# A routed feed-forward stage: longer token rows, routed parts first, ranks in single banks, an earlier norm and a later first scatter

**Profile.** How to read it: one execution, slowest core, us unless ns; L and a number is a source line. 1 busy time by engine, 2 the same in 40 slices (tenths; PEclk the granted TensorE clock), 3 DMA queues, 4 the chain that set the end, 5 groups by cost and what they waited for, 6 DMA issues and landing times. The chain is left out here.

```text
span 1616.3 us, 26408 instructions
## 1 busy us (share of the span) xinstructions
PE 1412.5 (87%) x9829; PEld 829.3 (51%) x9829; DVE 1143.3 (71%) x1786; ACT 859.9 (53%) x1573; POOL 356.5 (22%) x356
## 2 busy tenths in 40 slices
PE   7998899789999999999999998659878888858995
PEld 4664677423333333333333332247767776658885
DVE  4786666788999999999999992235546555426665
ACT  2555334127888888888888888323223333113332
POOL 0325802252310000000000010111222222235553
PEclk9999899758999999999999999579989999979998
DMA  6799755521433333334333311025544432375551
GB/s 204 274 320 349 241 174 124 92 66 50 99 72 60 61 61 60 60 61 60 60 60 60 61 47 56 7 85 114 120 131 118 129 95 56 83 181 163 169 175 66
DMA packets 115042, 182.92 MB, mean 113 GB/s; under 512 B 26392, under 2 KB 65708, under 8 KB 114920
## 3 DMA queue, kind: packets, MB, share of 16 engines
q1 hardware_dynamic: 90120, 124.32, 31.5%
q0 software_dynamic: 14336, 43.30, 9.4%
q10 hardware_dynamic: 10464, 13.64, 2.8%
HBM read 100.48 MB, written 81.65 MB: 113 GB/s over the span
## 5 line engine op out<-in xcount | busy, mean ns | idle before, releaser
L1677 DVE TENSOR_REDUCE i_saT<-h_sq 128x2 f32<-128x1024 f32 x512 | 621.9, 1223 | 39.7 <-PE h_sq L1554 27.5
L1643 ACT ACTIVATE h_p<-h_sk 128x512 f32<-128x512 f32 x999 | 543.7, 595 | 152.6 <-PE h_sk L1575 129.5
L1596 PE MATMUL h_po<-h_p,h_v 128*32 128x256 f32 (+1 forms) x3840 | 331.8, 418 | 6.8 <-ACT h_o L1650 4.9
L1575 PE MATMUL h_sk<-h_q,h_k 50*128 50x512 f32 x999 | 258.7, 507 | 16.6 <-ACT h_p L1643 16.0
L1554 PE MATMUL h_sq<-h_k,h_q 48*128 48x512 f32 x1024 | 223.6, 432 | 20.6 <-DVE i_saT L1677 16.8
L1575 PEld LDWEIGHTS h_sk<-h_q,h_k 50*128 50x128 f32 x999 | 96.8, 187 | 246.6 <-ACT h_p L1643 238.6
L1596 PEld LDWEIGHTS h_po<-h_p,h_v 128*32 128x32 f32 x3840 | 76.6, 109 | 183.8 <-issue 90.0
L1949 PE MATMUL f_ob<-w_experts,f_h 128*128 x1032 | 136.5, 289 | 10.6 <-issue 9.0
L1949 PEld LDWEIGHTS f_ob<-w_experts,f_h 128*128 128x128 f32 x1032 | 127.8, 193 | 18.8 <-issue 18.8
L2025 ACT ACTIVATE h_v<-f_pair 128x512 f32<-128x512 f32 x64 | 38.1, 595 | 178.3 <-PE f_pair L1942 178.2
L1554 PEld LDWEIGHTS h_sq<-h_k,h_q 48*128 48x128 f32 x1024 | 103.0, 197 | 43.1 <-DVE i_saT L1677 38.7
(11 more groups left out here) (252 smaller groups left out, 1707.3 us busy)
## 6 DMA issues: line engine op xcount, KB each, us to landing
h_q<-q_d SPq DMA_DIRECT2D x84, 128.0 KB, 5.8
h_k<-k_d SPq DMA_DIRECT2D x84, 128.0 KB, 6.7
ot_d<-h_o ACTq DMA_DIRECT2D x32, 256.0 KB, 2.7
q_d<-t_parts SPq DMA_DIRECT2D x12, 512.0 KB, 5.0
k_d<-t_parts SPq DMA_DIRECT2D x12, 512.0 KB, 5.1
rows_d<-h_place SPq DMA_DIRECT2D x4, 1028.0 KB, 16.8
rows_d<-f_rows SPq DMA_DIRECT2D x4, 1028.0 KB, 16.7
p_xin<-in_L_attn_x SPq DMA_DIRECT2D x8, 512.0 KB, 5.0
```

Of the source, the lines that this page charges most:

```text
L1575: ins = nc.tensor.matmul(spread_banks[bank_at(f + g)], k6[r][at, p, j * P:(j + 1) * P], q6[r][at, p, c * CH:(c + 1) * CH], start=True, sto ...
L1596: ins = nc.tensor.matmul(po[h * VW:(h + 1) * VW, at], vh[n % RING][:, j, h, :], probs[u % PR][:, h, at], start=j == 0 and part == 0, stop= ...
L1643: nc.scalar.activation(probs[u % PR][:, h, :], spread_banks[bank_at(f)], ACT.Exp, scale=DH ** -0.5).then_inc(exp_done, 1)
L1677: nc.vector.tensor_reduce(halfmax[n % 2][:, m, :], sq[slot % 2][:, :, :], AX.X, ALU.max)\
```

**Starting point.**

| | before |
|---|---|
| median of 3 runs | 1628.62 us (1611.58 to 1631.52) |
| the profiled execution, own time | 1618.15 us |
| its span | 1616.3 us |
| mean granted TensorE clock | 0.927 |
| PE busy | 1412.5 us (87%) |
| DVE busy | 1143.3 us (71%) |
| ACT busy | 859.9 us (53%) |
| POOL busy | 356.5 us (22%) |

**Task.**

```python
x = _rmsnorm(src + sa, norm1_w)                 # sa: head attention after its output projection
flat = x.reshape(S, C)                          # 4096 tokens of 256
shared = _swiglu(flat @ W_shared_in) @ W_shared_out
g_idx = jnp.argmax(softmax(flat @ Wg_gate + group_bias), axis=-1)
e_probs = softmax(where(in_group, flat @ We_gate + expert_bias, -inf))
topv, topi = jax.lax.top_k(e_probs * g_prob, 2) # two experts of the one group of four
h = _swiglu(flat @ W1_shared)                   # one hidden row of 512 for all experts
for e in range(E):
    routed = routed + h @ W2_experts[e] * w[:, e:e + 1]
out = _rmsnorm(x + shared + routed, norm2_w)
```

**Modification.** Each token's row grows from 1026 to 1040 numbers (4160 bytes), the two shares being followed by zeros. The routed hidden tiles become parts 0 to 3 and the shared pieces parts 4 to 7, so that a chunk's hidden rows are stored after part 3. Ranks and lists use single banks (shared with the output sums) and not the ring of pairs. Squares are taken after part 1 (were: 2), the root after part 2 (3), the norm after part 3 (4). The shared output is summed in two rounds, three pieces and then the last. The scatter of the first chunk's ranks moves from the end of the head-attention stage into the feed-forward stage, and the sum with the first branch (`whole_ya`) for the next chunk is moved behind the chunk's low parts.

```diff
-ROW = SHARES + 2
+FULL = 16
+ROW = SHARES + FULL
...
                 routing.constants(pool)
-                routing.send(pool, 0)
-                pool.wait_ge(routing.sent[0], Routing.SENDS)
                 pool.wait_ge(rests_done, len(ffw.pieces))
...
-        SLOTS_OF_CHUNK = 2 * KH
-        TILE_OF = {0: 0, 1: 1, 2: 2, 7: 3}
-        PIECE_OF = {3: 0, 4: 1, 5: 2, 6: 3}
-        RANK_AT, OUT_AT, ROOT_AT, TURN_AT, GATES_AT, LISTS_AT = 1, 1, 3, 5, 7, 6
+        PARTS_OF_CHUNK = TPC + KH
+        RANK_AT, OUT_AT, ROOT_AT, NORM_AT, TURN_AT, GATES_AT, LISTS_AT = 0, 1, 2, 3, 5, 7, 7
...
+        def banks_order():
+            for c in range(NCH):
+                if c:
+                    yield "RANK", c
+                if c == LASTS:
+                    yield "LISTS", 0
+                for j in range(TPC):
+                    yield "OUT", c, j
+            for t in range(TILES):
+                yield "SUM", t
...
+        fills = Fills(pair, sem("f_made"), sems("f_free"), pairs_order())
+        banks = Fills(ob, sem("f_tile_made"), sems("f_tile_free", 4), banks_order())
...
                 whole_ya(0)
                 for c in range(NCH):
-                    if c:
-                        routing.send(pool, c)
+                    routing.send(pool, c)
+                    for i in range(KH):
+                        low_parts(c, i)
+                        if i == 1 and c == LASTS:
+                            routing.gather_lists(pool)
                     if c < LASTS:
                         whole_ya(c + 1)
-                    else:
-                        routing.gather_lists(pool)
-                    for i in range(KH):
-                        low_parts(c, i)
...
                 def store_hidden(c):
-                    wait.ge(*fills.released((SLOTS_OF_CHUNK - 1, c)))
+                    wait.ge(*fills.released((TPC - 1, c)))
...
                 for c in range(NCH):
+                    if c and c + 1 < NCH:
+                        load_ya(c + 1)
+                    store_hidden(c)
+                    if c + 3 < NCH:
+                        load_values(c + 3)
                     if c + 2 < NCH:
                         load_xn(c + 2)
-                    if c + 3 < NCH:
-                        load_values(c + 3)
-                    store_hidden(c)
                     store_rest(c)
-                    if c + 2 < NCH:
-                        load_ya(c + 2)
...
+                def shared(c):
+                    for pieces in (range(KH - 1), range(KH - 1, KH)):
+                        pe.wait_ge(h_split, c * KH + pieces.stop)
+                        for j in range(TPC):
+                            key = ("OUT", c, j)
+                            if pieces.start == 0:
+                                pe.wait_ge(*banks.emptied(key))
+                            ins = output(banks.buffer(key)[:, 0, 0:D], lambda part, i: h[part][:, i, j * P:(j + 1) * P],
+                                         lambda part, i: wso[part][:, i, :], pieces)
+                            if pieces.stop == KH:
+                                ins.then_inc(banks.made, 1)
...
                         gate_hidden(c, f)
-                        if f == 0 and c:
-                            routing.weigh(dve, c)
                         if f == RANK_AT and c:
-                            routing.place(dve, c, fills)
+                            routing.place(dve, c, banks)
                         if f == OUT_AT and more:
                             routing.residual(dve, c + 1, fills)
-                        if f == 2 and more:
                             routing.squares(dve, c + 1)
...
-                        if f == 4 and more:
+                        if f == NORM_AT:
+                            if more:
+                                if c:
+                                    dve.wait_ge(rows_stored, c * 16)
+                                routing.normalise(dve, c + 1, normal(c + 1))
                             if c:
-                                dve.wait_ge(rows_stored, c * 16)
-                            routing.normalise(dve, c + 1, normal(c + 1))
+                                routing.weigh(dve, c)
```

More of the change, by code:

```diff
@@ L1015, in __init__ @@
         self.ranks = small.take(TPC + 1, CLASSES)
-        self.shares = [small.take(TPC, 2) for s in range(2)]
+        self.shares = [room.take(TPC, FULL) for room in (small, other)]
         self.spot = small.take(TPC)
@@ L1064, in constants @@
         gp.memset(flat(self.sums), 0.0).then_inc(done, 1)
+        for s in range(2):
+            gp.memset(flat(self.shares[s]), 0.0).then_inc(done, 1)
         gp.memset(self.zeros[:, :], 0.0).then_inc(done, 1)
@@ L1358, in pick, with take_lists @@
         v.tensor_copy(self.picks[:, :, :], both).then_inc(self.picked, 1)
-    def take_lists(self, dve, fills, signal):
+    def take_lists(self, dve, fills):
         key = ("LISTS", 0)
@@ L1757, in feed_forward @@
         pair = [ctx.enter_context(nc.psum_tensor(f"f_pair{i}", [P, 2, CH], F32)) for i in range(2)]
-        ob = [ctx.enter_context(nc.psum_tensor(f"f_ob{i}", [P, CH], F32)) for i in range(4)]
-        ya_in = sem("f_ya_in")
+        ob = [ctx.enter_context(nc.psum_tensor(f"f_ob{i}", [P, 1, CH], F32)) for i in range(4)]
+        ya_in = sems("f_ya_in")
         ya_whole = sem("f_ya_whole")
@@ L1780, in feed_forward, with pairs_order @@
         out_sent = sems("f_out_sent", SLOTS)
-        SLOTS_OF_CHUNK = 2 * KH
-        TILE_OF = {0: 0, 1: 1, 2: 2, 7: 3}
-        PIECE_OF = {3: 0, 4: 1, 5: 2, 6: 3}
-        RANK_AT, OUT_AT, ROOT_AT, TURN_AT, GATES_AT, LISTS_AT = 1, 1, 3, 5, 7, 6
+        PARTS_OF_CHUNK = TPC + KH
+        RANK_AT, OUT_AT, ROOT_AT, NORM_AT, TURN_AT, GATES_AT, LISTS_AT = 0, 1, 2, 3, 5, 7, 7
         LASTS = NCH - 1
-        def order():
+        def pairs_order():
             for c in range(NCH):
-                more = c < LASTS
-                for f in range(SLOTS_OF_CHUNK):
+                for f in range(PARTS_OF_CHUNK):
                     yield f, c
-                    if f == RANK_AT and c:
-                        yield "RANK", c
-                    if f == OUT_AT and more:
+                    if f == OUT_AT and c < LASTS:
                         yield "WO", c + 1
-                    if f == TURN_AT and more:
+                    if f == TURN_AT and c < LASTS:
                         yield "XT", c + 1
-                    if f == LISTS_AT and not more:
-                        yield "LISTS", 0
-                    if f == GATES_AT and more:
+                    if f == GATES_AT and c < LASTS:
                         yield "GATE", c + 1
@@ L1845, in _ @@
                 for c in range(NCH):
-                    if c:
-                        routing.send(pool, c)
+                    routing.send(pool, c)
[3 more added lines that the diff above has]
+                            routing.gather_lists(pool)
                     if c < LASTS:
                         whole_ya(c + 1)
-                    else:
-                        routing.gather_lists(pool)
-                    for i in range(KH):
-                        low_parts(c, i)
-                pool.wait_ge(*fills.released(("LISTS", 0)))
+                pool.wait_ge(*banks.released(("LISTS", 0)))
                 pool.wait_ge(zeros_stored, 2 * 16)
@@ L1878, in load_ya @@
                         wait.ge(rows_stored, (c - 1) * 16)
-                    sp.dma_start(rows[c % 2][:, :, REST:REST + D], tokens(ya_d, c)).then_inc(ya_in, 16)
+                    sp.dma_start(rows[c % 2][:, :, REST:REST + D], tokens(ya_d, c)).then_inc(ya_in[c % 2], 16)
                 def load_xn(c):
@@ L1904, in _ @@
                 load_ya(0)
+                load_ya(1)
                 for b in range(1, B):
@@ L1935, in hidden @@
                         for n, (k, a, b) in enumerate(terms):
-                            if f in TILE_OF:
-                                left = x1p[b][:, k, TILE_OF[f] * P:(TILE_OF[f] + 1) * P]
+                            if f < TPC:
+                                left = x1p[b][:, k, f * P:(f + 1) * P]
                                 right = ffw.routed[a][:, k, half * HID:(half + 1) * HID]
                             else:
-                                at = half * HID + PIECE_OF[f] * P
+                                at = half * HID + (f - TPC) * P
                                 left, right = ffw.shared[a][:, k, at:at + P], x1p[b][:, k, :]
@@ L1943, in hidden, with output @@
                     ins.then_inc(fills.made, 1)
-                def output(to, lhs, weight):
-                    terms = [(i, left, right) for i in range(KH) for left, right in PASSES]
+                def output(to, lhs, weight, pieces=range(KH)):
+                    terms = [(i, left, right) for i in pieces for left, right in PASSES]
                     for n, (i, left, right) in enumerate(terms):
-                        ins = nc.tensor.matmul(to, lhs(left, i), weight(right, i),
```

(63 more changed lines are left out.)

22 lines of the change are left out of this document (8 added, 14 removed).

**Forecast.** TensorE was taken to set the time between head attention and the sorted expert tiles, the gain being its gaps and slower clock: 14 + 26 + 12 + 11 + 5 = 68 us off 1628.6, so 1561 us, range 1532 to 1597.

**Effect.** Change in run time: -5.1%.

| | before | after |
|---|---|---|
| median | 1627.41 us (4 runs, 1611.58 to 1631.52) | 1540.95 us (4 runs, 1530.94 to 1553.21) |
| ratio, 95% interval | | 0.9489 (0.9392 to 0.9587) |
| the profiled execution, own time and span | 1618.15 and 1616.3 us | 1553.21 and 1551.4 us |
| mean granted TensorE clock | 0.927 | 0.942 |
| PE busy | 1412.5 us (87%) | 1410.1 us (91%) |

The change made the kernel 5.1% faster, 86 us by the medians. TensorE's work is the same (9829 matmuls each); what went is waiting, and some of the slower clock.

The account below looks back on a forecast made before the run.

Parts of the forecast that it names:

- The longer rows "cost nothing on the path": Longer token rows on the path: claimed to cost nothing, with no term in the sum.
- The seam, 14 us: Seam between the stages, 27.0 us: no longer ending on the scatter, which needs 13.1 us to land, gives 14 us.
- "In the new place only GpSimd is busy with" the scatter: Scatter of the first ranks, moved out of the seam: claimed to occupy only GpSimd in its new place.
- The norm, 26 of 32.8 us: Seven chunks, turning of tokens: earlier norm and GpSimd's sum no longer beside it remove 26 of 32.8 us of waiting.
- The clock, 12 us: Matmuls behind each norm wait: twelve took 4.80 us, the next twelve 2.93; without the gaps 12 us comes back.
- The gap, 11 us: Ahead of the first expert tile, a 16.5 us wait: hidden rows stored four parts earlier give 11 us.
- Ranks and lists in single banks, 5 us at most: Ring of pairs: ranks and lists in single banks take fills out of it, giving 5 us at most.
- The strongest way to the other side: Chunks: norm still late, VectorE and activations held; only seam and last gap won, 25 us, 1604 us; chance 0.13 within 2%.

**Why the prediction was right, and where it was wrong.**

The prediction was 1561 us, 68 us less, from five terms; measured were 1541 us by the median, ratio 0.9489 (0.9392 to 0.9587), and 75.4 us less from the end of the head attention to the end of the kernel in the two traces. The main cause is the one it named: TensorE's waits around the feed-forward chunks went. Its idle time in the chunks fell from 57.5 us to 27.3 us. The seam, from the issue of the last head output to the first hidden matmul, fell from 26.3 to 5.5 us, and the gap between the last shared matmul and the first expert's from 19.2 to 5.4 us. But a cause of these, the longer row, was put at nothing, and the prices of the moved scatter and of the earlier ranks were left out.

That the sum came near is in part luck. The five terms measured 20.8 (seam), 32.8 (norm), 10.9 (clock), 13.8 (gap) and 18.5 us (ring of PSUM banks), 96.8 us together and not 68; new waits that the prediction did not have, 11.0 us for ranks, 9.8 us in the first chunk and 0.3 us for the lists, took 21.1 us back, and the tiles took 0.3 us more.

**The longer rows "cost nothing on the path".** This step failed: they save time. A 1 MB store of hidden rows into rows of 4104 bytes took 17.1 us to land (median), into rows of 4160 bytes 6.9 us, for the same bytes. With the longer row alone the old kernel became 1.8% faster (ratio 0.9822, 0.9766 to 0.9877), 23.5 us by its stretches; with the row put back to 4104 bytes alone the new one lost 15.8 of its 75.4 us. In the old kernel the way from the store to TensorE is seen in the waits: the load of the next other-branch rows waits for the store, GpSimd's sum for the load, VectorE for GpSimd (18.0 us before, 5.2 us with the longer row), TensorE for VectorE's gate products. The landing times stood in the trace of before (the page lists 16.8 us for 1 MB of rows); the prediction did not use them.

**The seam, 14 us.** The stage no longer ends on the wait for the first ranks' scatter. The mechanism held, the term was mis-sized: the seam lost 20.8 us. The median landing of the four scatters (13.1 us) was taken for the wait, but the stage waits for the last of them. They were issued 1.3 to 1.8 us apart and landed 7.1, 11.6, 14.7 and 16.9 us after their issues, the last about 20.8 us after the last head output's issue; the next stage's first load comes about 3.2 us behind that. Where there is nothing to wait for, the stage starts 3.1 us after the output's issue.

**"In the new place only GpSimd is busy with" the scatter.** This step failed. Beside the scatter a store of 64 KB landed after 18.9 us, and after 7.3 us without it, and TensorE waited 9.8 us in the first chunk for what hung on it. With the scatter put back into the seam (one run) the chunks were 14.8 us shorter, the sum of all stretches only 10.3 us longer; with the scatter moved behind the first chunk's work, the 64 KB store landed after 8.3 us, but a store of rows was late instead, for 8.7 us. So about half of what the seam gave was paid back.

**The norm, 26 of 32.8 us.** TensorE's turning of the next chunk's tokens waited 32.8 us for the norm, and all of it went. With squares, root and norm alone put back by one part, 14.1 us of waiting and 20.5 us of the chunks came back, ratio 0.9601 (0.9550 to 0.9652): by the stretches the earlier norm gives the most of the parts that were taken out of the new kernel one by one (20.1 us, the row 15.8; the intervals of the two ratios, 0.9601 and 0.9637, overlap), yet less than half of its wait hangs on it alone. The prediction also put the wait down to GpSimd's sum falling beside the norm. In before it fell there in only three of the seven chunks, and with the longer row alone it fell there in none (a shorter GpSimd instruction stood there instead), and 30.3 us of the wait were left: moving the sum takes little of it by itself. What took the rest was not tried apart; the order of the parts is one candidate.

**The clock, 12 us.** The matmuls behind each wait for the norm were to run faster without it. PE busy in the chunks fell by 10.9 us for the same matmuls, the granted clock there rose from 0.91 to 0.96. (Seven times 1.9 us, the working given for this term, is 13.3 and not 12 us.) With the norm alone put back PE busy was 294.1 us at a clock of 0.93, as in before (294.2 us), which fits the reading that the slower matmuls stand behind waits.

**The gap, 11 us.** The gap ahead of the first expert tile lost 13.8 us. The early store of the hidden rows, to which the term was put, makes 4.0 us of that (gap 9.4 us with the store late and the loads kept ahead of it); the longer row alone took 8.6 us. So the size was near by luck and the reason mostly another.

**Ranks and lists in single banks, 5 us at most.** Waits for the ring of two pairs of PSUM banks fell by 18.5 us, of which the longer row alone took 10.9. The ranks brought a new wait of 11.0 us, 1.6 us a chunk: they are asked for one part sooner, and GpSimd's sum now falls on VectorE's split of the turned tokens, which the ranks come behind (3.42 us and not 1.22).

By the sum of the stretches, one trace each, the parts undone one by one give 15.8 (row), 20.1 (norm), 10.3 (scatter) and 10.6 us (early store with the loads ahead; by the ratios, 0.9505 and 0.9489, this one is not clear of the noise), together 56.8 of 75.4 us; the remaining 18.6 us lie in parts not tried alone or in their working together.

The strongest way to the other side, a norm still late, did not come: no chunk waits for it.

**What to carry to other kernels.**

Read how long the stores and scatters of a stage take to land before counting what a new order of the work gives: here 14 numbers more in a row more than halved a store's time, and a store that takes twice as long turns up as waits of quite other engines. Work moved off a seam keeps its transfers, and they stand beside others; look for what is issued next to it and who waits for that. When an experiment moves a wait in an in-order queue, move what stood behind it too, or it prices the queue.

**What was not expected of the hardware.**

- 14 numbers of padding a token: 1 MB of hidden rows stored into token rows of 4104 bytes landed after 13.3 to 17.8 us (15.3 median) and into rows of 4160 bytes after 6.6 to 10.0 us (6.9 median) in the same kernel otherwise. Which property of the length does it was not tried, nor whether it is the row in DRAM or its copy in SBUF, whose spacing changes with it.
- Four scatters of 128 numbers of 4 bytes held the stage 22.8 us when it waited for them, where a store of 256 KB issued just before them landed in 2.0 us, and a store beside them was late by 11.6 us (18.9 and 7.3 us). The Trainium skill, "DMA: Bandwidth & Descriptors", section "Specifications", states that transfers under 512 B are done as read-modify-write; the trace agrees in that such writes are slow, but no run here shows the mechanism, nor why the first scatter is slower than later ones (8.6 us median between 1100 and 1300 us of before, where 64 KB stores still landed after 6.9 us).
